# A two-lane hybrid kernel: second attention's products in pieces, identity turns beside the first scores, statistics behind the sum, GpSimd's adds for one lane

## The chip, the cores and the metric

The kernel runs on the eight cores of one Trainium2 chip. Each core works on two of the sixteen sequences. The metric is the device time of the slowest core in microseconds (us). A core has five engines: TensorE (PE in the profile, PEld for its weight loads), VectorE (DVE), ScalarE (ACT), GpSimd (POOL) and SyncE (SP), which here only issues DMAs.

## The reference, cut to what matters

Four residual layers follow each other, for 16 sequences of 512 tokens and 128 features, all in fp32. The second attention (`attn_b`) is where most of the change lies.

```python
x = x + attn_a(layernorm(x))       # 16 heads of 64, causal
x = x + ffn(layernorm(x))          # 8 experts, the best 2 of each token
x = x + attn_b(layernorm(x))       # 16 heads of 8
x = x + ffn(layernorm(x))

def attn_b(x):
    q, k, v = x @ Wq.T + bq, x @ Wk.T + bk, x @ Wv.T + bv
    scores = einsum('bqhd,bkhd->bhqk', q, k) * hd ** -0.5
    attn = softmax(scores * exp(-alpha * abs(i - j)))   # no mask
    return einsum('bhqk,bkhd->bqhd', attn, v) @ Wo.T + bo

def ffn(x):
    gate = two_largest(softmax(x @ Wg + bg)), divided by their sum
    return sum over experts e of gate[e] * (x @ We[e].T + be[e])
```

## The kernel before, in words

The two sequences of a core are two lanes. Every engine walks the same list of slots (`run`): a head, 68 slots of first attention, a tail with the mixture of experts, a head of second attention (12 slots), 68 slots of second attention, and a tail with the last mixture. Lane 1 runs `OFFSET` = 4 slots behind lane 0. The order on each engine is written out by hand by these slot numbers, and semaphores tie the engines together.

A unit of second attention is one head with one tile of 128 queries: 64 units a lane. In the loop of both lanes (`both_b`) each slot does one unit for each lane, in these steps:

- PE multiplies queries by keys into one bank of PSUM (L1355, 64 rows by 512 columns). Three single banks (`single_banks`) serve both lanes, so a score waits until DVE has read the score of three units before.
- DVE multiplies by the decay and takes the row's maximum (L1008).
- POOL subtracts from the maximum (L482).
- PE turns the unit three slots later (`LAG`), in eight transposes (L1370), and ACT takes the exponential (L658) one slot after that.

Every eight units of a lane (`GROUP`), that is every eight slots for a lane and every four for the two together, PE multiplies the values by eight finished units (`values_by_probs_b`, L1322): 16 matmuls of 256 columns in one burst, into the one shared bank O1. This stands behind the slot's scores and turns (`rest_b`, at place `GROUP_AT` = 1). ACT keeps the result two slots later (`keep_group`), and every second group PE turns the four heads (`turn_quad`, L1330) and DVE divides them by the row sums (`normalise_quad`, L987 and L990). The burst waits until the other lane's results have left the bank. In the trace each of these fp32 matmuls has two records, so a burst counts x32; so have the matmuls of `sum_scaled` (L1143).

`keep_clock` (L1190) makes PE turn the identity into a bank that nobody reads: 24 turns ahead of lane 0's first scores (`CLOCK_TURNS`), and 16 before lane 1's heads are turned (`HEAD_TURNS`, in `turn_heads_b`).

Between the layers, DVE adds up the mixture (`finish_mix`, L904) and takes the statistics of the next layernorm (`deviations`, L791, L806, L809), POOL takes the power (L433), DVE normalises (L815), PE transposes (`transpose_input`, L1111) and projects. SP and ACT then stack lane 0's queries and keys by DMA (`stack_rows`, L274), and the first score waits for them.

In a mixture, tiles 0 and 1 are summed by DVE (`mix`, L891) and tiles 2 and 3 are scaled by ACT (L698) and summed on PE against the identity (`sum_scaled`, L1143). Where `POOL_SUMS` is true, tile 2 is summed by POOL instead (`sum_tile`, L455 and L459); in the last mixture that holds for both lanes.

## Time and profile before

| what | us |
|---|---|
| median of 3 runs | 392.16 |
| lowest and highest of them | 391.2 to 393.73 |
| the profiled execution's own time | 392.2 |
| its span, slowest core (core 4) | 390.4 |
| spans of the other cores | 387.9 to 390.1 |

The span runs from the first to the last instruction; 1.8 us of the execution's time lie around it. "Busy" on PE includes the drain of a matmul, so that a PE that is always busy isn't at its peak; what an instruction costs the next one is read from the distance of their starts.

### The profile page before, as it was taken

How to read it: one execution, taken by the hardware profiler on the slowest of the kernel's cores; microseconds unless marked ns; L12 is line 12 of the kernel's file. 1: busy time of each engine (PE TensorE's matmuls, PEld its weight loads, DVE VectorE, ACT ScalarE, POOL GpSimd, SP SyncE). 2: the span in 40 equal slices, each digit the busy share in tenths (PEclk: the TensorE clock that was granted, in tenths of full speed). 3: DMA queues.
4: the chain of work that ended last, by engine and by line, in shares of the span. 5: the costliest groups of instructions: out<-in, count | busy, mean ns of one | idle time of the engine just before them, and what ended most of it. 6: DMA issues, size and time to landing. Idle time of an engine off the chain costs nothing.

```text
span 390.4 us, 10701 instructions; the slowest of 8 cores (387.9 to 390.4 us)
## 1 busy us (share of the span) xinstructions
PE 340.7 (87%) x3708; PEld 251.1 (64%) x3708; DVE 247.0 (63%) x1001; ACT 259.6 (66%) x700; POOL 182.7 (47%) x293
## 2 busy tenths in 40 slices
PE   0587898899889998899899987899999999998993
PEld 0355665666557665665698875666667666766782
DVE  1676655554555455552047795887878878755797
ACT  1349898999999999996203931476767667572382
POOL 2515333433444444444411040898788878772133
PEclk9999899999999999998999999699999999999999
DMA  6830000000000000000000004615114000000001
GB/s 173 234 42 3 0 3 3 1 2 2 3 1 2 3 3 2 2 0 3 2 0 2 0 3 75 121 26 84 26 30 82 6 2 4 2 2 2 1 3 54
DMA packets 11365, 9.78 MB, mean 25 GB/s; under 512 B 2704, under 2 KB 8752, under 8 KB 11312
## 3 DMA queue, kind: packets, MB, share of 16 engines
q1 hardware_dynamic: 9680, 7.86, 10.0%
q10 hardware_dynamic: 1632, 1.25, 1.5%
q8 instruction: 30, 0.49, 0.5%
q14 instruction: 23, 0.19, 0.2%
HBM read 4.38 MB, written 0.52 MB: 13 GB/s over the span
## 4 chain that ended last, share of the span: by engine, by line
PE 65%; DVE 12%; issue 11%; ACT 5%; DMA 4%; POOL 2%; SPq 1%; DVEq 0%; ACTq 0%; POOLq 0%
PE R L1370 9%; PE O L1322 8%; PE O L1218 7%; PE R L1246 7%; PE R L1265 5%; PE O L1103 5%; PE R L1355 5%; PE O L1104 3%; DMA heads_a<-in 3%; PE O L1105 3%; DVE tokens L891 3%; PE R L1304 3%; PE O L1355 2%; ACT units L618 2%; DVE units L931 2%
## 5 line engine op out<-in xcount | busy, mean ns | idle before, releaser
L473 POOL TENSOR_SCALAR units<-units,inverse_sum 128x128 f32<-128x128 f32 (+3 forms) x128 | 66.4, 532 | 98.7 <-DVE inverse_sum L920 98.5
L482 POOL TENSOR_SCALAR units<-units,max_b 128x512 f32<-128x512 f32 x128 | 86.6, 694 | 29.4 <-DVE max_b L1008 29.2
L931 DVE CUSTOM_DVE_ANT_0 units<-R,causal 128x128 f32<-128x128 f32 (+3 forms) x128 | 57.9, 485 | 62.7 <-issue 30.0
L658 ACT ACTIVATE probs_t<-R 128x512 f32<-128x512 f32 x128 | 68.6, 614 | 41.2 <-PE R L1370 40.8
L618 ACT ACTIVATE units<-units,neg_max 128x128 f32<-128x128 f32 (+3 forms) x128 | 72.6, 574 | 5.5 <-DVE neg_max L931 5.5
L1008 DVE CUSTOM_DVE_ANT_0 units<-R,decay 128x512 f32<-128x512 f32 x86 | 56.5, 686 | 14.4 <-issue 11.6
L1370 PE MATMUL R<-ident,units 64*128 64x64 f32 x1024 | 56.2, 230 | 1.4 <-POOL units L482 0.8
L605 ACT ACTIVATE probs_t<-R 128x128 f32<-128x128 f32 (+3 forms) x128 | 49.4, 444 | 6.2 <-PE R L1265 5.9
L1370 PEld LDWEIGHTS R<-ident,units 64*128 64x128 f32 x1024 | 48.7, 142 | 5.5 <-issue 2.1
L1246 PE MATMUL R<-parts 64*128 64x384 f32 (+3 forms) x384 | 48.9, 349 | 0.6 <-ACT probs_t L605 0.5
L1265 PE MATMUL R<-ident,units 64*128 64x64 f32 x640 | 34.2, 229 | 14.0 <-DVE neg_max L931 10.2
L1265 PEld LDWEIGHTS R<-ident,units 64*128 64x128 f32 x640 | 28.9, 141 | 23.0 <-issue 15.0
L1355 PE MATMUL R<-parts 64*128 64x512 f32 x86 | 40.5, 503 | 2.6 <-DMA parts<-heads_a 0.7
L1218 PE MATMUL O<-probs_t,tokens 128*64 128x512 f32 (+3 forms) x256 | 39.3, 450 | 1.5 <-issue 1.5
L1246 PEld LDWEIGHTS R<-parts 64*128 64x128 f32 x384 | 31.2, 189 | 11.2 <-issue 7.5
L1008 DVE CUSTOM_DVE_ANT_0 units<-O,decay 128x512 f32<-128x512 f32 x42 | 28.8, 686 | 8.6 <-issue 8.6
L1322 PE MATMUL O<-probs_t,heads_a 128*32 128x256 f32 x512 | 31.0, 382 | 1.1 <-DVE tokens L990 1.1
L1218 PEld LDWEIGHTS O<-probs_t,tokens 128*64 128x64 f32 x256 | 18.1, 140 | 20.7 <-issue 17.0
L618 ACT ACTIVATION_READ_ACCUMULATOR units<-units,neg_max 128x1 f32 x128 | 27.0, 211 | 0.0
L433 POOL TENSOR_TENSOR rstd<-var_eps,minus_half 128x4 f32<-128x4 f32 x8 | 8.3, 1040 | 38.7 <-DVE var_eps L809 38.7
L1355 PEld LDWEIGHTS R<-parts 64*128 64x128 f32 x86 | 16.4, 198 | 12.3 <-DVE max_b L1008 7.4
L1322 PEld LDWEIGHTS O<-probs_t,heads_a 128*32 128x32 f32 x512 | 16.0, 109 | 12.1 <-issue 3.4
(146 smaller groups left out, 589.1 us busy)
## 6 DMA issues: line engine op xcount, KB each, us to landing
parts<-heads_a SPq DMA_DIRECT2D x58, 64.0 KB, 2.4
heads_a<-in SPq DMA_DIRECT2D x2, 512.0 KB, 10.8
tokens<-in SPq DMA_DIRECT2D x2, 256.0 KB, 6.0
probs_t<-in ACTq DMA_DIRECT2D x2, 256.0 KB, 6.8
probs_t<-in SPq DMA_DIRECT2D x2, 256.0 KB, 9.5
wo_sb<-in SPq DMA_DIRECT2D x1, 512.0 KB, 13.4
out<-tokens SPq DMA_DIRECT2D x4, 128.0 KB, 1.9
decay<-in SPq DMA_DIRECT2D x1, 448.0 KB, 6.8
```

Source lines behind the costliest of these rows:

```text
L473: nc.gpsimd.tensor_scalar(probs_a[l][:, m % P_SLOTS[A], 0:cols], probs_a[l][:, m % P_SLOTS[A], 0:cols], inverse_sum[l][:, m:m + 1], 1.0, A ...
L482: nc.gpsimd.tensor_scalar(logits_b[l][:, m % P_SLOTS[B], :], logits_b[l][:, m % P_SLOTS[B], :], -1.0, max_b[l][:, m:m + 1], ALU.mult, ALU. ...
L618: nc.scalar.activation(probs_a[l][:, e % P_SLOTS[A], 0:cols], probs_a[l][:, e % P_SLOTS[A], 0:cols], ACT.Exp, scale=-1.0, bias=neg_max[l][ ...
L658: nc.scalar.activation(probs_tb[l][:, t // 2 % PT_SLOTS_B, :, P * (i % 2):P * (i % 2) + P].rearrange("p j (a c) -> p a j c", a=2), turned_ ...
L931: nc.vector.tensor_tensor_reduce(out=probs_a[l][:, n % P_SLOTS[A], 0:cols], in0=scores_bank(l, n)[:, 0:cols], in1=causal[:, SEQ - cols:SEQ ...
L1008: nc.vector.tensor_tensor_reduce(out=logits_b[l][:, e % P_SLOTS[B], :], in0=single_bank(l, e), in1=decay[:, first:first + SEQ], scale=1.0, ...
L1218: mm = nc.tensor.matmul(O[l][DK * hh:DK * hh + DK, P * j:SEQ], v_a[l][:, j, DK * (h % V_HEADS):DK * (h % V_HEADS) + DK], probs_t[l][:, h % ...
L1246: mm = nc.tensor.matmul(scores_bank(l, n)[:, 0:cols], q[rows, slot, queries], k[rows, slot, 0:cols], start=(which == 0), stop=(which == 2))
L1265: mm = nc.tensor.transpose(to[:, half, HALF_P * j:HALF_P * j + HALF_P], of[rows, P * j:P * j + P], ident[rows, rows])
L1322: mm = nc.tensor.matmul(shared_bank[ROW * hh:ROW * hh + ROW, HALF * half:HALF * half + HALF], v_b[l][:, j, QUAD * g + hh:QUAD * g + hh + 2 ...
L1355: nc.tensor.matmul(single_bank(l, n), q_stack[l][rows, g, P * i:P * i + P], k_pad[l][rows, 2 * (g % 2) + hh // 2, :], start=True, stop=Tru ...
L1370: mm = nc.tensor.transpose(to[:, half, HALF_P * j:HALF_P * j + HALF_P], of[rows, P * j:P * j + P], ident[rows, rows])
```

## The change

There are five parts.

1. The product burst is cut: `values_by_probs_b` takes one of the four key tiles `j` at a time, and `GROUP_AT` = [1, 1, 1, 2] puts three of them (12 matmuls) where the burst was, and the fourth (4 matmuls) at the end of the next slot. The waits stand before the first piece, and the signal behind the last. The ring of turned units has six places instead of five; the plain queries and keys and the raw heads move in memory to make room.
2. `CLOCK_TURNS` is 10 for lane 0 and 8 for lane 1, where 24 stood behind lane 1's values. While lane 0 is alone (its slots 0, 1 and 2), 4 identity turns follow each score (`LONE_TURNS`). `HEAD_TURNS` falls from 16 to 8.
3. The statistics for second attention are taken right behind the mixture's sum, in the tail's last slot, lane 0's normalising comes one slot earlier on DVE and its transposes one slot earlier on PE.
4. In the first mixture ACT copies the turned gates before it scales, and PE's biases come one slot earlier.
5. In the last mixture POOL adds for lane 0 alone; lane 1's tile 2 goes to PE.

```diff
-PT_SLOTS_B = 5
+PT_SLOTS_B = 6
-POOL_SUMS = [[False, False], [True, True]]
+POOL_SUMS = [[False, False], [True, False]]
-CLOCK_TURNS = 24
-HEAD_TURNS = 16
-GROUP_AT, KEEP_AT, TURN_AT, NORMALISE_AT = 1, 3, 4, 5
-NORMALISE_B_AT = [1, 3]
+CLOCK_TURNS = [10, 8]
+LONE_TURNS = 4
+HEAD_TURNS = 8
+GROUP_AT = [1, 1, 1, 2]
+KEEP_AT, TURN_AT, NORMALISE_AT = 3, 4, 5
+TURN_INPUT_AT = [3, 4]
+NORMALISE_B_AT = [0, 3]
...
+                if k == TAIL_SLOTS[A] - 1:
                     dve.wait_ge(mixed[l], 3)
                     deviations(l, B, 0, stream[l])
...
-            def values_by_probs_b(l, r):
+            def values_by_probs_b(l, r, j):
...
-                for j in range(TILES):
-                    for hh in range(QUAD):
-                        mm = nc.tensor.matmul(shared_bank[...], v_b[l][...], probs_tb[l][...], start=(j == 0), stop=(j == TILES - 1))
-                mm.then_inc(pvb_done[l], 1)
+                for hh in range(QUAD):
+                    mm = nc.tensor.matmul(shared_bank[...], v_b[l][...], probs_tb[l][...], start=(j == 0), stop=(j == TILES - 1))
+                if j == TILES - 1:
+                    mm.then_inc(pvb_done[l], 1)
...
+            def products_b(l, n):
                 m = n - LAG[B]
+                for j, at in enumerate(GROUP_AT):
+                    r, place = divmod(m - GROUP - at, GROUP)
+                    if place == 0 and 0 <= r < GROUPS - 1:
+                        values_by_probs_b(l, r, j)
...
             def step_b(l, n):
                 scores_b([(l, n)] if n < UNITS else [])
+                if n < LAG[B]:
+                    keep_clock(duo[1][:, 1, :], LONE_TURNS)
...
-                    if l == LANES[-1]:
-                        keep_clock(duo[2][:, 0, :], CLOCK_TURNS)
+                    keep_clock(duo[2][:, 0, :], CLOCK_TURNS[l])
```

On PE, in the loop of both lanes, lane 0's first burst with the slots around it stood so (R and O are banks, the last digit is the lane or bank number, `parts` are queries and keys, `units` scores, `heads_a` the values):

```order
L1355 MATMUL R0<-parts0 128x512
L1370 MATMUL R1<-ident,units0 128x64 x8
L1370 MATMUL R1<-ident,units1 128x64 x8
L1355 MATMUL R0<-parts1 128x512
L1322 MATMUL O1<-probs_t0,heads_a0 32x256 x16
L1355 MATMUL O0<-parts0 128x512
L1370 MATMUL R2<-ident,units0 128x64 x8
L1370 MATMUL R2<-ident,units1 128x64 x8
L1355 MATMUL R0<-parts1 128x512
L1355 MATMUL R0<-parts0 128x512
```

and stands now so (line numbers are some lines higher):

```order
L1360 MATMUL R0<-parts0 128x512
L1375 MATMUL R1<-ident,units0 128x64 x8
L1375 MATMUL R1<-ident,units1 128x64 x8
L1360 MATMUL R0<-parts1 128x512
L1326 MATMUL O1<-probs_t0,heads_a0 32x256 x12
L1360 MATMUL O0<-parts0 128x512
L1375 MATMUL R2<-ident,units0 128x64 x8
L1375 MATMUL R2<-ident,units1 128x64 x8
L1360 MATMUL R0<-parts1 128x512
L1326 MATMUL O1<-probs_t0,heads_a0 32x256 x4
L1360 MATMUL R0<-parts0 128x512
```

Four of the sixteen matmuls have moved behind the next slot's two scores and two turns; the tail's last groups keep all sixteen together.

On PE, ahead of lane 0's first units, between lane 1's values and the second unit's turn, stood:

```order
L1184 MATMUL O1<-bv_sb,probs_t1 128x128 x4
L1190 MATMUL R2<-ident 128x128 x24
L1355 MATMUL R0<-parts0 128x512
L1355 MATMUL O0<-parts0 128x512
L1355 MATMUL R0<-parts0 128x512 x2
L1370 MATMUL R2<-ident,units0 128x64 x8
L1355 MATMUL O0<-parts0 128x512
L1370 MATMUL R1<-ident,units0 128x64 x8
```

and now stand 8 turns there, and three times 4 between the scores:

```order
L1188 MATMUL O1<-bv_sb,probs_t1 128x128 x4
L1194 MATMUL R2<-ident 128x128 x8
L1360 MATMUL R0<-parts0 128x512
L1194 MATMUL R1<-ident 128x128 x4
L1360 MATMUL O0<-parts0 128x512
L1194 MATMUL R1<-ident 128x128 x4
L1360 MATMUL R0<-parts0 128x512
L1194 MATMUL R1<-ident 128x128 x4
L1360 MATMUL R0<-parts0 128x512
L1375 MATMUL R2<-ident,units0 128x64 x8
L1360 MATMUL O0<-parts0 128x512
L1375 MATMUL R1<-ident,units0 128x64 x8
```

The ten turns of lane 0 stand further up, between lane 0's values and lane 1's transposes.

On DVE, behind lane 0's mixture sum (`tokens0`, `stats0` are lane 0's, `gates1` lane 1's), stood:

```order
L904 TENSOR_TENSOR tokens0<-tokens0,O0 128x256
L904 TENSOR_TENSOR tokens0<-resid0,O0 128x128 x2
L891 SCALAR_TENSOR_TENSOR tokens1<-heads_a1,gates1,tokens1 128x128 x4
L791 BN_STATS stats0<-tokens0 128x6 x4
L806 BN_AGGR mean_var0<-stats0 128x2 x4
L809 TENSOR_SCALAR var_eps0<-mean_var0 128x4
L891 SCALAR_TENSOR_TENSOR tokens1<-heads_a1,gates1,tokens1 128x128 x4
L815 TENSOR_SCALAR tokens0<-tokens0,mean_var0,rstd0 128x128 x4
L891 SCALAR_TENSOR_TENSOR tokens1<-heads_a1,gates1,tokens1 128x128 x4
L904 TENSOR_TENSOR tokens1<-tokens1,O1 128x256
```

and now:

```order
L908 TENSOR_TENSOR tokens0<-tokens0,O0 128x256
L908 TENSOR_TENSOR tokens0<-resid0,O0 128x128 x2
L795 BN_STATS stats0<-tokens0 128x6 x4
L810 BN_AGGR mean_var0<-stats0 128x2 x4
L813 TENSOR_SCALAR var_eps0<-mean_var0 128x4
L895 SCALAR_TENSOR_TENSOR tokens1<-heads_a1,gates1,tokens1 128x128 x4
L819 TENSOR_SCALAR tokens0<-tokens0,mean_var0,rstd0 128x128 x4
L895 SCALAR_TENSOR_TENSOR tokens1<-heads_a1,gates1,tokens1 128x128 x8
L908 TENSOR_TENSOR tokens1<-tokens1,O1 128x256
```

Lane 0's statistics have moved ahead of four of lane 1's twelve sums, and its normalising stands behind four of them, where it stood behind eight. No other row of DVE changes place in that stretch.

## Rows read from the trace of the kernel before

**Rows 1.** First line of the page.

```profile
span 390.4 us, 10701 instructions; the slowest of 8 cores (387.9 to 390.4 us)
```

**Rows 2.** Busy time by stretch (us, then PE, PEld, DVE, ACT, POOL, clock, DMA).

```profile
251.00:264.17 13.17, 12.69 (x207) 9.57 (x203) 11.54 (x39) 9.82 (x20) 12.34 (x20) 0.91 0.27 45
264.17:327.00 62.83, 60.75 (x1018) 42.73 (x1018) 49.40 (x169) 41.02 (x84) 51.16 (x76) 1.00 0.21 35
```

**Rows 3.** PE in order of time, one interval between two product groups.

```profile
264.17 1.93 PE L1322 MATMUL O<-probs_t,heads_a 128*32 128x256 f32 x32
266.03 0.49 PE L1355 MATMUL R<-parts 64*128 64x512 f32 x1
...
266.71 0.47 PE L1355 MATMUL O<-parts 64*128 64x512 f32 x1
...
266.83 0.47 PE L1355 MATMUL R<-parts 64*128 64x512 f32 x1
...
268.12 0.50 PE L1355 MATMUL O<-parts 64*128 64x512 f32 x1
...
270.50 1.93 PE L1322 MATMUL O<-probs_t,heads_a 128*32 128x256 f32 x32
```

**Rows 4.** DVE in order of time, same interval.

```profile
266.70 0.69 DVE L1008 CUSTOM_DVE_ANT_0 units<-R,decay 128x512 f32<-128x512 f32 x1 [1.36 <-issue]
...
267.36 0.69 DVE L1008 CUSTOM_DVE_ANT_0 units<-O,decay 128x512 f32<-128x512 f32 x1
```

**Rows 5.** POOL in order of time, same interval.

```profile
267.60 5.40 POOL L482 TENSOR_SCALAR units<-units,max_b 128x512 f32<-128x512 f32 x8 [0.95 <-DVE max_b L1008]
```

**Rows 6.** PE in order of time: first, fifth and last product group of the loop.

```profile
257.81 1.93 PE L1322 MATMUL O<-probs_t,heads_a 128*32 128x256 f32 x32
...
284.41 1.93 PE L1322 MATMUL O<-probs_t,heads_a 128*32 128x256 f32 x32 [0.37 <-DVE tokens L990]
...
337.83 1.99 PE L1322 MATMUL O<-probs_t,heads_a 128*32 128x256 f32 x32 [0.39 <-DVE tokens L990]
```

**Rows 7.** PE in order of time, ahead of lane 0's first scores.

```profile
239.69 2.78 PE L1190 MATMUL R<-ident 128*128 128x128 f32 x24
243.16 0.46 PE L1355 MATMUL R<-parts 64*128 64x512 f32 x1 [0.69 <-DMA parts<-heads_a]
```

**Rows 8.** Busy time in two stretches of lane 0's start, columns as in rows 2.

```profile
244.00:246.00 2.00, 1.12 (x11) 0.66 (x10) 2.00 (x6) 0.03 (x1) 0.77 (x2) 1.00 0.91 174
...
248.00:250.00 2.00, 2.00 (x17) 1.35 (x15) 1.93 (x7) 0.60 (x1) 1.66 (x3) 0.50 0.63 102
```

**Rows 9.** DVE in order of time: lane 0's fourth unit.

```profile
246.23 0.69 DVE L1008 CUSTOM_DVE_ANT_0 units<-R,decay 128x512 f32<-128x512 f32 x1
```

**Rows 10.** DVE, then SP's queue, in order of time, ahead of the stacking DMAs.

```profile
236.21 0.69 DVE L973 TENSOR_TENSOR heads_a<-probs_t,heads_a 128x512 fp32r<-128x512 f32 x1
...
236.93 10.36 SPq L274 DMA_DIRECT2D parts<-heads_a  x15
```

**Rows 11.** PE, then DVE, in order of time, at lane 1's turned heads.

```profile
358.46 1.91 PE L1190 MATMUL R<-ident 128*128 128x128 f32 x16
...
359.35 1.28 DVE L815 TENSOR_SCALAR tokens<-resid,mean_var,rstd 128x128 f32<-128x128 f32 x4
```

**Rows 12.** DVE, POOL, then PE, in order of time, in the last mixture.

```profile
374.18 1.13 DVE L891 SCALAR_TENSOR_TENSOR tokens<-heads_a,gates,tokens 128x128 f32<-128x128 f32 x4
...
380.95 1.61 DVE L891 SCALAR_TENSOR_TENSOR tokens<-heads_a,gates,tokens 128x128 f32<-128x128 f32 x2
...
387.01 0.62 DVE L904 TENSOR_TENSOR tokens<-tokens,O 128x256 f32<-128x256 f32 x2
...
381.11 2.76 POOL L455 TENSOR_TENSOR heads_a<-heads_a 128x512 f32<-128x512 f32 x3 [0.76 <-ACT heads_a L698]
...
381.34 0.91 PE L1157 MATMUL O<-be_sb,gates_t 128*128 128x128 f32 x6 [0.26 <-ACT gates_t L705]
...
382.60 1.95 PE L1143 MATMUL O<-heads_a,ident 128*128 128x128 f32 x16
```

More of the change, by code:

```diff
@@ L209, in hybrid_kernel @@
         x_plain_b = [t[:, 0:SEQ] for t in arena]
-        qk_f = [t[:, TB:TB + 2 * SEQ].rearrange("p (a q) -> p a q", a=2) for t in arena]
-        heads_b_t, raw_b = [t[:, 0, :] for t in qk_f], [t[:, 1, :] for t in qk_f]
+        qk_f = [t[:, TB - 2 * SEQ:TB].rearrange("p (a q) -> p a q", a=2) for t in arena]
+        heads_b_t, raw_b = [t[:, 0, :] for t in qk_f], [t[:, 7, :] for t in heads_a]
         heads_b = [t.rearrange("p i (h d) -> p i h d", d=HD) for t in normed]
@@ L715, in mixture @@
                     exponentials(l, stage)
+                if k == SCALE_AT[stage] and stage == A:
+                    transposed_gates(l, stage)
                 if 0 <= k - SCALE_AT[stage] < SCALED_PRODUCTS:
                     scale_product(l, stage, MIXED_PRODUCTS + k - SCALE_AT[stage])
-                if k == SCALE_AT[stage] + 1:
+                if k == SCALE_AT[stage] + 1 and stage == B:
                     transposed_gates(l, stage)
@@ L1306, in project_a @@
                 mm.then_inc(woa_done[l], 1)
-            def values_by_probs_b(l, r):
-                pe.wait_ge(ptb_ready[l], GROUP * (r + 1))
+            def values_by_probs_b(l, r, j):
                 g, half = r // 2, r % 2
-                if r % 2 == l:
-                    if l == 0 and r == 0:
-                        pe.wait_ge(vb_ready[1], 1)
-                    else:
-                        pe.wait_ge(hb_ready[1 - l], (r + l) // 2)
-                else:
-                    pe.wait_ge(ob_ready[1 - l], r + l)
-                for j in range(TILES):
-                    for hh in range(QUAD):
-                        mm = nc.tensor.matmul(shared_bank[ROW * hh:ROW * hh + ROW, HALF * half:HALF * half + HALF], v_b[l][:, j, QUAD * g + hh:QUAD * g + hh + 2, :].rearrange("p h c -> p (h c)"),
-                                              probs_tb[l][:, (QUAD * r + HEAD_ORDER.index(hh)) % PT_SLOTS_B, j, :], start=(j == 0), stop=(j == TILES - 1))
-                mm.then_inc(pvb_done[l], 1)
+                if j == 0:
+                    pe.wait_ge(ptb_ready[l], GROUP * (r + 1))
+                    if r % 2 == l:
+                        if l == 0 and r == 0:
+                            pe.wait_ge(vb_ready[1], 1)
+                        else:
+                            pe.wait_ge(hb_ready[1 - l], (r + l) // 2)
+                    else:
+                        pe.wait_ge(ob_ready[1 - l], r + l)
+                for hh in range(QUAD):
+                    mm = nc.tensor.matmul(shared_bank[ROW * hh:ROW * hh + ROW, HALF * half:HALF * half + HALF], v_b[l][:, j, QUAD * g + hh:QUAD * g + hh + 2, :].rearrange("p h c -> p (h c)"),
+                                          probs_tb[l][:, (QUAD * r + HEAD_ORDER.index(hh)) % PT_SLOTS_B, j, :], start=(j == 0), stop=(j == TILES - 1))
+                if j == TILES - 1:
+                    mm.then_inc(pvb_done[l], 1)
             def turn_quad(l, g):
@@ L1398, in both_b @@
                 for l in LANES:
-                    rest_b(l, n[l])
+                    products_b(l, n[l])
+                    quads_b(l, n[l])
             def turn_heads_b(l):
@@ L1455, in head_b @@
             def head_b(l, k):
-                if k == 4:
+                if k == TURN_INPUT_AT[l]:
                     transpose_input(l, B, 0)
@@ L1461, in head_b @@
                     value_b(l)
-                    if l == LANES[-1]:
-                        keep_clock(duo[2][:, 0, :], CLOCK_TURNS)
+                    keep_clock(duo[2][:, 0, :], CLOCK_TURNS[l])
             def tail_b(l, k):
                 if k == 0:
-                    values_by_probs_b(l, GROUPS - 1)
+                    for j in range(TILES):
+                        values_by_probs_b(l, GROUPS - 1, j)
                 if k == 2:
```

19 lines of the change are left out of this document (8 added, 11 removed).

## Prediction

> **What bounds the kernel now.** I read the stretches first, then each engine in order of time in three places: one interval of the second attention's loop, the start of lane 0's units, and the last mixture. The sum is made against the profiled execution's 392.2 us, whose span is 390.4 [rows 1]; that is the median of the runs shown, 392.16.
>
> In the second attention's loop PE is busy 60.75 of 62.83 us, POOL 51.16, DVE 49.40 and ACT 41.02 [rows 2]. The reader should see that nobody is the bound all the time. Between two product bursts the starts are 6.33 us apart, 264.17 to 270.50 [rows 3]. The burst holds PE for 1.86 us, until the score at 266.03. DVE runs dry behind it: it has stood for 1.36 us when it starts at 266.70, that is 0.67 behind the score [rows 3, 4]. POOL stands for 0.95 us and then works 5.40 us on eight units, 0.675 each [rows 5]. From there DVE sets the pace: the slot behind the burst's took PE only 0.80 us (266.03 to 266.83), the next one 1.29 (to 268.12), since the score at 268.12 waits for DVE to free its bank [rows 3]. So an interval is the burst, plus 0.67, plus some units of DVE at 0.61 to 0.66 each (266.70 to 267.36 is one) [rows 4]. Some intervals are longer, since the burst waits for DVE's normalising of the other lane, as at 284.41 with 0.37 us [rows 6]. There are thirteen bursts in the loop, the first at 257.81 and the last at 337.83: twelve intervals of 6.67 us in the mean [rows 6].
>
> **The pieces.** The 16 matmuls take 1.86 us, 0.116 each; the four that are moved 0.465. If they come where PE would stand, each burst gives back 0.465 us. Where do they come? Call the end of the first piece zero. In the rows the next slot's scores issue at 0 and 0.68, and the slot behind that starts at 0.80 (266.03, 266.71, 266.83) [rows 3]. Its first score shares PE with the tail of the slot before. Now the 4 matmuls follow the second score, which streams for about 0.23: they run from 0.91 to 1.38. The third score issues at 1.38 instead of 0.80, and reaches DVE at 1.38 + 0.67 = 2.05. DVE is through with the first two at 0.67 + 0.66 + 0.61 = 1.94. So DVE loses 0.11, and about 0.03 more at the fourth score, which has the turns ahead of it. The fifth waited until 2.09 for its bank (268.12) and finds its place. I take 0.465 - 0.135 = 0.33 us a burst: 13 x 0.33 = 4.3 us. Bounds: nothing, if the moved piece costs what it saves, and 13 x 0.465 = 6.0. POOL's 5.40 lies under the new 6.0 us of a plain interval, with 0.6 to spare [rows 5]. The intervals that wait for the normalising are the same chain, burst, 0.67 and DVE's units, and win the same. ACT's keeping is two slots behind the burst and one behind the last piece; ACT is busy 41.02 of 62.83, so it isn't late [rows 2]. With six places in the ring no exponential has to wait for the moved piece. The moved heads and queries cost nothing: they are the same instructions.
>
> **Identity turns and lane 0's start.** Ahead of the scores 24 turns take 2.78 us, about 0.116 each, and end at 242.47; PE then stands for 0.69 until the stacking DMA has landed and scores at 243.16 [rows 7]. With 8 turns PE is through at 240.6 and stands for 2.5 us. Each of lane 0's first three scores is then followed by 4 turns, 0.46 us. At the full clock of 2.4 GHz scores follow each other by 0.69: the fourth at 245.2, ready for DVE at 245.9. DVE takes the fourth unit at 246.23 now [rows 9], so this costs nothing. At 1.2 GHz a score with its turns takes twice that, 1.38: the fourth issues at 247.3, DVE has it at 248.0, 1.8 us late. In the rows the clock has fallen in this place already: 0.50 granted, i.e. 1.2 GHz, in 248 to 250, after a stretch of sparse work (PE 1.12 of 2 us in 244 to 246), and POOL is busy 1.66 of 2 us in spite of it [rows 8]. From 251.00 on it is busy 12.34 of 13.17 [rows 2]. So holding the clock gives little, up to 0.34 in these two microseconds and about 0.5 in all, and losing it 3 us earlier costs up to 1.8. Eight cores sit at different points of this, and the slowest counts. I take 0.5 us lost. Bounds: 0.5 gained, 1.8 lost. Lane 0's ten turns (1.16 us) stand where PE waits for lane 1's normalising, and cost nothing.
>
> The Trainium skill ("TensorE: Matmul & The Clock Gate", what's actually happening) says that the slow clock is the default and activity releases it. It speaks against taking 16 turns out of a gap. [...]
>
> **Statistics behind the sum.** Lane 0's chain of statistics, power and normalising ends about 1 us earlier. But DVE does the same instructions between lane 0's sum and its own splitting of lane 0's queries, which ends at 236.9, and SP starts stacking at 236.93 [rows 10]. DVE is full there, so the start of the DMAs doesn't move: nothing, between 0.3 gained and 0.3 lost. The gates' copy ahead of ACT's scaling delays that by one small instruction, and the biases are only moved: nothing.
>
> **Lane 1's heads.** 16 turns from 358.46 take 1.91 us [rows 11]; 8 fewer let the heads be turned some 0.6 earlier. Next is lane 0's normalising on DVE, from 359.35 to 360.63 [rows 11], for which the transposes behind the heads wait as before. I take 0.1 us gained; at most 0.6.
>
> **The last mixture.** Four of DVE's sums take 1.13 us undisturbed (374.18), and two take 1.61 at 380.95, while POOL adds at 381.11: a microsecond lost [rows 12]. With POOL silent for lane 1, DVE is ready for its final sum about 1.4 us before 387.01. But PE now has lane 1's tile 2: 8 more matmuls, and 8 take 1.95 with the drain, 1.8 without (382.60) [rows 12]. Its biases start at 381.34 as before; now they and the two products that are ready take until 383.8, the other two with a bias until 385.8, and with the drain the sum is there at 386.0. DVE's last sum then starts at 386.1 instead of 387.01: 0.9 us gained. Bounds: nothing, if PE is late for another reason, and 1.4.
>
> The Trainium skill ("SBUF — State Buffer", who interferes with whom) says that a DVE instruction with two SBUF inputs and a GpSimd instruction that reads SBUF exclude each other. By that alone all of DVE's loss goes, 1.4 us. The trace agrees for DVE [rows 12], and by my sum PE keeps 0.5 of it.
>
> **Sum.** 392.2 - 4.3 + 0.5 - 0.1 - 0.9 = 387.4 us. This case's own range, by its bounds short of the extremes, is 385.2 to 389.8.
>
> **Rivals.**
>
> A. The pieces buy nothing. The second piece stands before the third score, and DVE is dry then too. For it: PE is busy 97% of the loop [rows 2], so there seems no hole for 0.465 us. Against it: busy counts the drain, and the score at 268.12 waited, 1.29 us behind 266.83 [rows 3]. Only the tail's 1.0 is left, less the 0.5: 391.7.
>
> B. Everything goes to its better bound: the moved piece is wholly hidden, 6.0, the clock holds, 0.5, the tail gives 1.3: 384.4. For it: DVE's loss of 0.135 hangs on 0.1 us of my issue times. Against it: the third score is late by the rows.
>
> C. Slower than before: the clock. With 2.5 us empty instead of 0.69 the clock falls before the first scores, and stays at 1.2 GHz through the first intervals of the loop. An interval at full clock has about 5.6 us of issue on PE (6.33 less 0.75 in which it waited); at half clock that is 11.2, so each one costs 5 us. Since 4.8 is to be gained, it decides from one interval more at the low level on: with two, 387.4 + 10 = 397. For it: the clock is down in this place already, behind sparse work [rows 8]. Against it: under the loop's load it came back, 0.91 in the mean of 251 to 264 and 1.00 from then on [rows 2], and that load doesn't fall.
>
> **Chances.** The forecast 0.65, A 0.15, B 0.15, C 0.05. The range is 384.2 to 390.7: it takes in B and most of the way to A. One per cent, 3.9 us, is about what a measurement of this kernel tells from no change; the bound is 388.2. Of the forecast's share 0.6 lies below it, with B 0.75; same is A's share and the rest, 0.20; slower is C, 0.05.
>
> **What would show it.** The distance between bursts of a plain interval should be about 6.0 instead of 6.33, DVE's idle time behind a burst about 0.9 instead of 1.36, POOL's about 0.6, and the third score 0.58 later behind the burst. The first score should stay at about 243.2 on the slowest core, the slow clock be there or not. In the last mixture POOL should have one row of adds instead of two, and DVE's last sum wait for PE. I am wrong if the plain intervals stay at 6.3, or if the fourth unit of lane 0 reaches DVE over 2 us later than the rows show, or if the clock is low beyond the first burst.

## The result, and the profile after

The kernel after takes 393.69 us in the median (391.33 to 395.26), 392.48 for the kernel before beside it: a ratio of 1.0028, with an interval of 1.0016 to 1.0039. So it is slower by 0.3%, which is little, but clear of the noise. In some executions the cores of one die run at a lower clock and take some per cent longer; the ratios leave these out, and the medians hold them. The forecast was 387.4 with a range to 390.7, and it missed. The profiled execution took 392.94 us, and its slowest core is core 1.

```profile
span 391.1 us, 10725 instructions; the slowest of 8 cores (386.3 to 391.1 us)
```

The 0.7 us between the two spans, core 4 before and core 1 after, is the sum of four stretches, each read from the starts of PE's rows. The first score starts at 242.35 instead of 243.16, which is -0.81 (the cores of the kernel before differ by up to 3 us already when they start the first mixture, ahead of any changed instruction). From there to the first burst it takes 17.72 us instead of 14.65: **+3.07**. From the first burst to the last, fifteen intervals, it takes 96.24 instead of 97.72: **-1.48**. From the last burst to the end, 34.8 instead of 34.9: **-0.1** or less. So the loop gained a third of what was forecast, the start ate twice that, and the end gained next to nothing.

**The loop.** PE in order of time in core 1, the interval that answers to [rows 3]:

```profile
266.33 1.50 PE L1326 MATMUL O<-probs_t,heads_a 128*32 128x256 f32 x24
267.76 0.50 PE L1360 MATMUL R<-parts 64*128 64x512 f32 x1
...
268.44 0.48 PE L1360 MATMUL O<-parts 64*128 64x512 f32 x1
...
268.85 0.64 PE L1326 MATMUL O<-probs_t,heads_a 128*32 128x256 f32 x8
269.42 0.49 PE L1360 MATMUL R<-parts 64*128 64x512 f32 x1
...
272.64 1.50 PE L1326 MATMUL O<-probs_t,heads_a 128*32 128x256 f32 x24
```

The burst is shorter, as it should be: the next slot's score comes 1.43 us behind its start (it was 1.86). The moved piece stands where the prediction had it, behind the second score. But it starts 0.41 us behind that score, where 0.23 of stream was reckoned with, and the third score issues 0.57 us behind the piece's start, where four matmuls in the middle of a burst cost 0.465. So the third score comes 1.66 us behind the first (267.76 to 269.42), where 1.38 was forecast and 0.80 stood before. The interval is 6.31 us instead of 6.33. DVE in the same interval, answering to [rows 4]:

```profile
266.82 0.69 DVE L1012 CUSTOM_DVE_ANT_0 units<-R,decay 128x512 f32<-128x512 f32 x1
...
268.44 0.69 DVE L1012 CUSTOM_DVE_ANT_0 units<-R,decay 128x512 f32<-128x512 f32 x1 [0.93 <-issue]
...
269.10 0.69 DVE L1012 CUSTOM_DVE_ANT_0 units<-O,decay 128x512 f32<-128x512 f32 x1
...
270.09 0.69 DVE L1012 CUSTOM_DVE_ANT_0 units<-R,decay 128x512 f32<-128x512 f32 x1 [0.29 <-issue]
...
270.75 0.69 DVE L1012 CUSTOM_DVE_ANT_0 units<-R,decay 128x512 f32<-128x512 f32 x1
```

DVE's idle time behind the burst fell from 1.36 to 0.93 us, as forecast (ahead of 268.44), and 0.29 came back two units later. From start to start the account closes: the step over the burst is 1.62 us (266.82 to 268.44), 0.44 less than the 2.06 before, and the two steps around the late score are 0.99 and 0.66 (269.10 to 270.09 to 270.75), where a unit takes 0.61 when its score is there. So 0.43 of the 0.44 went again. POOL shows the same two holes where [rows 5] had one of 0.95:

```profile
269.35 1.37 POOL L485 TENSOR_SCALAR units<-units,max_b 128x512 f32<-128x512 f32 x2 [0.63 <-DVE max_b L1012]
271.00 4.05 POOL L485 TENSOR_SCALAR units<-units,max_b 128x512 f32<-128x512 f32 x6 [0.28 <-DVE max_b L1012]
```

**The start.** PE in core 1, answering to [rows 7], then DVE, answering to [rows 9]:

```profile
238.88 1.04 PE L1194 MATMUL R<-ident 128*128 128x128 f32 x8
242.35 0.68 PE L1360 MATMUL R<-parts 64*128 64x512 f32 x1 [2.43 <-DMA parts<-heads_a]
242.96 1.12 PE L1194 MATMUL R<-ident 128*128 128x128 f32 x4
244.01 0.79 PE L1360 MATMUL O<-parts 64*128 64x512 f32 x1
...
247.54 0.79 PE L1360 MATMUL R<-parts 64*128 64x512 f32 x1
```

```profile
248.52 0.69 DVE L1012 CUSTOM_DVE_ANT_0 units<-R,decay 128x512 f32<-128x512 f32 x1 [1.07 <-PE R L1360]
```

Eight turns end at 239.9, PE is empty for 2.43 us, and the scores then follow each other by 1.77 us, each with four turns of 1.12. DVE takes the fourth unit 6.17 us behind the first score; before it was 3.07 (243.16 to 246.23) [rows 7, 9]. The stretches show the clock (the number before the last two):

```profile
240.00:242.00 2.00, 0.00 (x0) 0.00 (x0) 0.46 (x1) 0.00 (x0) 0.00 (x0) 1.00 0.61 101
242.00:244.00 2.00, 1.65 (x5) 0.93 (x5) 0.79 (x3) 0.00 (x0) 0.00 (x0) 0.61 0.86 159
...
254.00:256.00 2.00, 2.00 (x29) 1.79 (x26) 1.54 (x7) 1.60 (x4) 2.00 (x4) 0.50 0.09 14
256.00:258.00 2.00, 1.94 (x34) 1.43 (x33) 2.00 (x7) 1.94 (x5) 1.88 (x3) 0.98 0.00 0
```

PE does nothing in 240 to 242, and from then on 0.50 is granted, 1.2 GHz, until about 256, with PE busy all the time. In the kernel before, the clock was still 1.00 in 244 to 246 [rows 8]. The eight cores of the kernel after differ: from first score to first burst it takes 17.57 to 17.80 us in cores 1, 3 and 5, 16.32 in core 0, 15.1 to 15.3 in two, and 14.3 in cores 2 and 7, which keep the full clock from the first score to the burst. The empty stretch alone doesn't decide: six cores have 2.4 to 2.5 us of it, and in two of them, 2 and 6, the clock is still up behind the first scores. The other two, 4 and 7, had it down further up, so that their turns took longer and left 0.91 and 0.76 us. The slowest core counts.

**The end.** DVE and POOL in the last mixture, answering to [rows 12]:

```profile
375.91 1.14 DVE L895 SCALAR_TENSOR_TENSOR tokens<-heads_a,gates,tokens 128x128 f32<-128x128 f32 x4
...
380.08 2.15 DVE L895 SCALAR_TENSOR_TENSOR tokens<-heads_a,gates,tokens 128x128 f32<-128x128 f32 x4
...
382.68 0.60 DVE L895 SCALAR_TENSOR_TENSOR tokens<-heads_a,gates,tokens 128x128 f32<-128x128 f32 x2
...
387.88 0.42 DVE L908 TENSOR_TENSOR tokens<-tokens,O 128x256 f32<-128x256 f32 x1 [0.71 <-PE O L1147]
```

```profile
378.58 2.97 POOL L458 TENSOR_TENSOR heads_a<-heads_a 128x512 f32<-128x512 f32 x3 [11.71 <-ACT heads_a L700]
```

Lane 1's sums are undisturbed now: two take 0.60 (382.68), not 1.61, and the last sum waits 0.71 us for PE, as forecast. While POOL adds for lane 0, four of DVE's sums still take 2.15 us (380.08) instead of 1.14 (375.91). The Trainium skill ("SBUF — State Buffer", who interferes with whom) has such instructions of DVE and GpSimd exclude each other, and these two rows agree.

What took this gain stands further up. First core 1 around the place where its clock falls, then two microseconds of the experts' first products in it, with 0.50 granted, and the like in core 6, with 1.00:

```profile
362.00:364.00 2.00, 1.48 (x14) 1.32 (x13) 1.53 (x6) 0.43 (x1) 0.00 (x0) 1.00 0.00 0
364.00:366.00 2.00, 2.00 (x12) 1.71 (x13) 1.58 (x11) 0.27 (x1) 0.15 (x1) 0.83 0.01 4
```

```profile
366.00:368.00 2.00, 2.00 (x6) 1.57 (x5) 1.38 (x7) 0.93 (x2) 0.87 (x1) 0.50 0.00 0
```

```profile
364.00:366.00 2.00, 2.00 (x12) 1.40 (x10) 1.39 (x7) 1.80 (x5) 0.70 (x1) 1.00 0.00 0
```

In six of the eight cores the granted clock is down for some 3 us between 354 and 369. In five of the six it falls at one place, 1.2 to 2.0 us behind the start of the last mixture's first products for the gates. These are twelve matmuls of 8 columns each, and PE stands idle ahead of them (0.52 us in core 1, whose gates start at 363.30 and whose clock falls at 365.3). The experts' first products follow and run in part at the low clock, with PE fully busy. Core 6 has the same instructions and the same idle time, and no fall. Last burst to end is 33.5 and 33.6 us in the two cores without it, 34.8 in five of the six with it, and 34.2 in the sixth, where it falls at 354, ahead of the last burst. Before, no core had it, and the stretch took 34.7 to 34.9.

### The profile page after: what moved, and what is told of

Same layout as the page of the kernel before. It is cut to its first block, busy times and chain, and to the rows that moved or that the text cites. A ratio compares the mean times of both kernels' runs of the same rounds, so it can differ in the third digit from the quotient of the medians.

```text
span 391.1 us, 10725 instructions; the slowest of 8 cores (386.3 to 391.1 us)
## 1 busy us (share of the span) xinstructions
PE 345.1 (88%) x3722; PEld 252.6 (65%) x3722; DVE 247.2 (63%) x1001; ACT 262.2 (67%) x700; POOL 180.0 (46%) x289
## 4 chain that ended last, share of the span: by engine, by line
PE 69%; issue 9%; DVE 8%; ACT 6%; DMA 4%; POOL 1%; SPq 1%; DVEq 0%; ACTq 0%; POOLq 0%
PE R L1375 10%; PE O L1326 9%; PE O L1222 7%; PE R L1250 7%; PE R L1269 5%; PE O L1107 5%; PE R L1360 4%; PE O L1108 3%; DMA heads_a<-in 3%; PE O L1109 3%; PE R L1308 3%; PE O L1360 2%; ACT units L620 2%; PE R L1107 2%; DVE units L935 2%
## 5 line engine op out<-in xcount | busy, mean ns | idle before, releaser
L476 POOL TENSOR_SCALAR units<-units,inverse_sum 128x128 f32<-128x128 f32 (+3 forms) x128 | 66.4, 532 | 97.1 <-DVE inverse_sum L924 96.9
L1375 PE MATMUL R<-ident,units 64*128 64x64 f32 x1024 | 60.5, 233 | 0.4 <-POOL units L485 0.4
L1375 PEld LDWEIGHTS R<-ident,units 64*128 64x128 f32 x1024 | 51.9, 143 | 4.1 <-issue 1.8
L1269 PE MATMUL R<-ident,units 64*128 64x64 f32 x640 | 34.0, 228 | 13.8 <-DVE neg_max L935 9.7
L1360 PE MATMUL R<-parts 64*128 64x512 f32 x86 | 41.9, 516 | 3.2 <-DMA parts<-heads_a 2.4
L1269 PEld LDWEIGHTS R<-ident,units 64*128 64x128 f32 x640 | 28.7, 140 | 22.9 <-issue 14.9
L1222 PE MATMUL O<-probs_t,tokens 128*64 128x512 f32 (+3 forms) x256 | 38.0, 438 | 1.6 <-issue 1.6
L1326 PE MATMUL O<-probs_t,heads_a 128*32 128x256 f32 x512 | 33.9, 384 | 1.6 <-DVE tokens L994 1.6
L1222 PEld LDWEIGHTS O<-probs_t,tokens 128*64 128x64 f32 x256 | 17.8, 136 | 19.7 <-issue 15.9
L1326 PEld LDWEIGHTS O<-probs_t,heads_a 128*32 128x32 f32 x512 | 14.0, 109 | 13.6 <-issue 6.7
```

The source lines that it names most:

```text
L476: nc.gpsimd.tensor_scalar(probs_a[l][:, m % P_SLOTS[A], 0:cols], probs_a[l][:, m % P_SLOTS[A], 0:cols], inverse_sum[l][:, m:m + 1], 1.0, A ...
L1222: mm = nc.tensor.matmul(O[l][DK * hh:DK * hh + DK, P * j:SEQ], v_a[l][:, j, DK * (h % V_HEADS):DK * (h % V_HEADS) + DK], probs_t[l][:, h % ...
L1269: mm = nc.tensor.transpose(to[:, half, HALF_P * j:HALF_P * j + HALF_P], of[rows, P * j:P * j + P], ident[rows, rows])
L1326: mm = nc.tensor.matmul(shared_bank[ROW * hh:ROW * hh + ROW, HALF * half:HALF * half + HALF], v_b[l][:, j, QUAD * g + hh:QUAD * g + hh + 2 ...
L1360: nc.tensor.matmul(single_bank(l, n), q_stack[l][rows, g, P * i:P * i + P], k_pad[l][rows, 2 * (g % 2) + hh // 2, :], start=True, stop=Tru ...
L1375: mm = nc.tensor.transpose(to[:, half, HALF_P * j:HALF_P * j + HALF_P], of[rows, P * j:P * j + P], ident[rows, rows])
```

## The experiments

Each kernel's profile gives three distances for each of its eight cores, between starts of PE's rows: from lane 0's first score to the first burst (start), from the first to the last burst (fifteen intervals, loop), and from the last burst to the end of the core's span (end). The last column but one counts the cores with a granted clock below 1 between 345 and 375 us.

| kernel | start | loop | end | low | ratio to before |
|---|---|---|---|---|---|
| before | 14.5-14.8 | 97.7-97.8 | 34.7-34.9 | 0 | |
| after | 14.3-17.8 | 96.2 (96.9) | 33.5-34.8 | 6 | 1.0028 [1.0016, 1.0039] |
| e1_turns24 | 14.3-15.0 | 96.2 | 33.6-34.8 | 7 | 0.9942 [0.9923, 0.9961] |
| e2_nolone | 14.7-14.9 | 96.2 | 33.5-34.8 | 4 | 0.9958 [0.9938, 0.9979] |
| e3_head16 | 14.3-17.8 | 96.2 (97.1) | 33.8-35.1 | 3 | 1.0013 [0.9991, 1.0035] |
| e4_whole | 14.3-17.8 | 97.8 | 33.6-34.8 | 2 | 1.0034 [1.0019, 1.0049] |
| e5_late | 15.2-17.8 | 92.5 (93.2) | 33.5-34.8 | 7 | 0.9937 [0.9913, 0.9961] |
| e6_drop | 15.1-17.8 | 91.6-91.8 | 33.5-34.8 | 1 | one run, 388.24 us |
| e7_pool | 14.5-15.0 | 97.7-97.8 | 33.8-33.9 (35.1) | 1 | 0.9970 [0.9950, 0.9991] |
| e8_all | 14.3-15.0 | 92.5-92.6 | 33.8-35.2 | 5 | 0.9876 [0.9851, 0.9902] |
| e9_half | 14.3-15.0 | 91.7 (92.2) | 33.8-35.1 | 3 | one run, 386.39 us |
| e10_stats | 14.5-14.9 | 97.7-97.8 | 34.7 (36.2) | 1 | 1.0034 [1.0011, 1.0057] |
| e11_only8 | 14.5-14.9 | 97.7-97.8 | 34.4-34.5 (35.7) | 1 | 1.0007 [0.9984, 1.0031] |
| e12_heads0 | 14.3-15.0 | 91.7 (92.1) | 33.5-33.6 (35.9) | 1 | one run, 385.07 us |
| e13_heads40 | 14.3-14.8 | 91.7 (92.4) | 36.4-36.5 (39.0) | 3 | one run, 389.75 us |
| e14_starts | 14.3-17.8 | 97.8 | 34.8-35.1 | 0 | 1.0061 [1.0041, 1.0081] |
| e15_best | 14.3-14.8 | 91.7 (92.1) | 33.5 (36.0) | 2 | 0.9842 [0.9817, 0.9866] |

In brackets behind a distance is the highest value of the few cores that stand apart.

**e1_turns24**, the kernel after with 24 turns again ahead of lane 0's scores:

```diff
-CLOCK_TURNS = [10, 8]
+CLOCK_TURNS = [10, 24]
```

> The changed kernel with 24 turns again behind lane 1's values (10 stay for lane 0), so that PE stands 0.7 us before the first score and not 2.4. Theory S (the empty stretch lets the clock fall before the first scores): from the first score to the first product burst all cores need 14.3 to 15.3 us, none 16 or more, and the median falls by 1.5 to 3 us against the changed kernel, to about 391 us. Rival R (the turns between the scores are what costs, at whatever clock): three cores or so stay at 17 us or more and the median stays at 393.7.

The start fell to 14.3 to 15.0 us in all cores, and the ratio to 0.9942. PE in its core 1:

```profile
238.30 2.78 PE L1194 MATMUL R<-ident 128*128 128x128 f32 x24
241.83 0.46 PE L1360 MATMUL R<-parts 64*128 64x512 f32 x1 [0.75 <-DMA parts<-heads_a]
...
242.81 0.49 PE L1360 MATMUL O<-parts 64*128 64x512 f32 x1
...
244.84 0.50 PE L1360 MATMUL R<-parts 64*128 64x512 f32 x1
```

With 0.75 us empty instead of 2.43, the same scores and turns run at the full clock, 1.00 us apart (241.83 to 244.84 is three of them). That is more than the 0.69 that the prediction took (0.23 for the score, 0.46 for four turns): a score of 64 rows and turns of 128 rows follow each other, as in the loop's moved piece.

**e2_nolone**, after without the turns beside the first scores:

```diff
-LONE_TURNS = 4
+LONE_TURNS = 0
```

> The changed kernel without the 4 turns behind each of lane 0's first three scores; 8 turns stay behind lane 1's values. Theory S: the clock falls before the first scores in most cores, but without turns to do at half rate the first burst comes 14.5 to 15.5 us behind the first score; against the changed kernel the median falls by 1 to 2.5 us. Rival R gives the same here, and differs in the kernel with 24 turns. Rival H (the turns hold the clock up and would be missed): 16 us or more in several cores, and the median rises.

The clock is down for about 10 us in every core, and still the start takes 14.7 to 14.9. So neither half does harm alone: the turns beside the scores did none with 24 turns ahead, and the empty stretch does none without them. What costs 3 us is the gap together with turns that then run at 1.2 GHz between scores for which DVE waits.

**e14_starts**, the kernel before with the start's turns alone (its `step_b` gets the turns behind the scores of slots 0 to 2):

```diff
-CLOCK_TURNS = 24
+CLOCK_TURNS = [10, 8]
+LONE_TURNS = 4
```

> The kernel before with the start's identity turns alone as in the change: 10 and 8 instead of 24 ahead of the scores, 4 behind each of lane 0's first scores; 16 head turns. Theory: start to first burst 17.5 to 17.8 us in some cores (14.5 to 14.8 in before), median +1.5 to +3 us. Theory S expects besides that the low stretch in the tail comes in 3 or more of 8 cores, theory H in 0 or 1. Rival to both (the start's cost comes from the changed heads and statistics around it): start 14.5 to 15 everywhere, median unchanged.

The start is 17.8 in five cores, 16.5 in two and 14.3 in one, and the median rises to 394.41 us, from 391.91, a ratio of 1.0061. So this part alone costs twice what the whole change lost, and the start's changed heads and statistics have no share in it. PE in its slowest core has the same gap and the same distances:

```profile
238.24 1.04 PE L1191 MATMUL R<-ident 128*128 128x128 f32 x8
241.71 0.76 PE L1356 MATMUL R<-parts 64*128 64x512 f32 x1 [2.44 <-DMA parts<-heads_a]
...
246.98 0.79 PE L1356 MATMUL R<-parts 64*128 64x512 f32 x1
```

**e4_whole**, after with the burst in one piece, at its old place:

```diff
-GROUP_AT = [1, 1, 1, 2]
+GROUP_AT = [1, 1, 1, 1]
```

> The changed kernel with the product burst whole again (all four key tiles at place 1). Theory P (the moved piece costs nearly what it saves): the 13 intervals from the first to the fourteenth burst take 86.4 us instead of 85.1, 0.1 us each, and the median rises by 1.3 us. If the forecast's 0.33 us a burst were right and something else had eaten it, they would take 89.4.

The loop went back to 97.8 us, so the pieces are worth 1.6 us in fifteen intervals. The median should have risen by 1.3 us and did not: 393.47 against 393.69. In the profile two cores have the low clock in the end here, and six in the kernel after, which goes the right way; that it makes up for the loop in the median is not shown.

**e5_late** and **e6_drop**: the moved piece one slot later still (at place 3, ACT's keeping at 4), and left out. e6_drop leaves the fourth key tile out of the values' sum in all groups but the last, with a smaller scale in the exponential.

```diff
-GROUP_AT = [1, 1, 1, 2]
-KEEP_AT, TURN_AT, NORMALISE_AT = 3, 4, 5
+GROUP_AT = [1, 1, 1, 3]
+KEEP_AT, TURN_AT, NORMALISE_AT = 4, 4, 5
```

> The changed kernel with the fourth key tile one slot later still (place 3 instead of 2), and ACT keeping the group one slot later (4 instead of 3). Theory P (the piece stands in front of the third score, for which DVE runs dry; each entry into the 128-row products costs PE some 0.28 us beside the matmuls): at place 3 PE has its hole, the intervals without a quad's turn fall to about 5.9 us, and the 13 intervals from the first to the fourteenth burst take 80 to 82 us instead of 85.1; the median falls by 3 to 5 us against the changed kernel. Rival G (POOL or the latency through the engines bounds the interval): they stay within 84.5 to 86.

> The changed kernel without the moved piece: in the seven groups of the loop of each lane the fourth key tile is left out of the products (the tail's groups have it), and the exponential is taken with a scale of -0.01 so that the sums stay above zero. Theory P: intervals without a quad's turn fall from 6.3 to about 5.9 us and the 13 intervals take about 80 us. Rival G: they stay at 84.5 to 86, since something other than PE's order sets them.

Thirteen intervals took 81.05 us with the late piece and 80.8 without one, against 86.4 before and 85.1 after. PE, then DVE, in the slowest core of e5_late:

```profile
264.18 0.64 PE L1326 MATMUL O<-probs_t,heads_a 128*32 128x256 f32 x8
264.75 0.49 PE L1360 MATMUL R<-parts 64*128 64x512 f32 x1
...
266.73 1.50 PE L1326 MATMUL O<-probs_t,heads_a 128*32 128x256 f32 x24
...
272.57 1.50 PE L1326 MATMUL O<-probs_t,heads_a 128*32 128x256 f32 x24
```

```profile
264.23 0.69 DVE L1012 CUSTOM_DVE_ANT_0 units<-R,decay 128x512 f32<-128x512 f32 x1
...
264.84 0.68 DVE L1012 CUSTOM_DVE_ANT_0 units<-O,decay 128x512 f32<-128x512 f32 x1
...
268.84 0.69 DVE L1012 CUSTOM_DVE_ANT_0 units<-R,decay 128x512 f32<-128x512 f32 x1 [0.86 <-issue]
```

The piece costs PE the same 0.57 us (264.18 to 264.75), but DVE works on through it (264.23, 264.84), since it has a score in hand there. In this interval it stands for 0.86 us behind the burst and for nothing else, and the interval is 5.84 us (266.73 to 272.57). Even the intervals that wait for the normalising became shorter: of the first four, 6.74 and 7.17 in the kernel before are 6.58 and 6.74 in e8_all, which has the same late place.

**e3_head16** and **e11_only8**: after with 16 head turns, and before with 8, nothing else changed.

```diff
-HEAD_TURNS = 8
+HEAD_TURNS = 16
```

> The changed kernel with 16 turns again before lane 1's heads. Theory T (with 8 turns the clock falls once in the tail, in five of eight cores): no core is at the low clock behind 350 us, and from the last product burst to the end all cores need 33.6 us; the median falls by 0.5 to 1.2 us. Rival: the turns are on the path and the tail is 0.6 us longer in every core.

> The kernel before with 8 turns instead of 16 ahead of the heads' turning, nothing else. Theory H (the halved turns let the clock fall): the low stretch at 358 to 368 in 5 or more of 8 cores, each with its end about 1.2 us longer than the others; from the last burst to the end 34.7 without it, 35.9 with it; median +0.5 to +1.2 us. Rival S (what decides is where a core's earlier low clock ended, so the start, not the heads): 0 to 2 of 8 cores, as in the kernels whose start is as before, and the median within 0.5 us of before.

With 16 turns three cores of e3_head16 had the low clock, not none, and the end without it was 33.8 us, 0.3 longer than with 8.

**e7_pool**, before with the POOL part alone:

```diff
-POOL_SUMS = [[False, False], [True, True]]
+POOL_SUMS = [[False, False], [True, False]]
```

> The kernel before with one part of the change: POOL adds for lane 0 alone in the last mixture, lane 1's tile 2 goes to PE. By the forecast 0.9 us faster: from the last product burst to the end 33.9 us instead of 34.8 in all cores. Rival: PE's sums are late and nothing is gained, 34.8.

The end is 33.8 to 33.9 us in seven cores instead of 34.7 to 34.9, so the POOL part gives 0.9 to 1.0. In e11_only8 it is 34.4 to 34.5 in seven cores: eight turns fewer give 0.3, and the low clock came in one core of eight only. My theory that the halved turns let it fall was wrong. Two more kernels, both with two pieces late and 24 turns at the start, tested it from the ends. Against e9_half, with its 16, the first has none, and the second has 40:

```diff
-HEAD_TURNS = 16
+HEAD_TURNS = 0
```

> The kernel with two pieces late, the start's 24 turns and the products in pieces, but no turns at all ahead of the heads' turning. Theory H: the low stretch in 7 or 8 of 8 cores. Rival S: about half, 2 to 6 of 8, as with 16 turns. The end without low clock is 33.2 to 33.8 in both.

> The same with 40 turns ahead of the heads' turning, 4.6 us. Theory H: the low stretch in none or one of 8 cores. Rival S: 2 to 6 of 8. The end is 2.0 to 2.9 us longer than with 16 in both, by 24 x 0.116 less what was idle.

Without turns there was one core of eight with the low clock, with 40 there were three. A second profile of the kernel without turns had two. In e15_best, core 5 has it twice, in 347 to 351 and in 357 to 361, and core 1, about 1 us further on in the same work, not at all:

```profile
359.00:361.00 2.00, 2.00 (x6) 1.54 (x5) 1.38 (x7) 1.00 (x2) 0.87 (x1) 0.50 0.00 0
```

```profile
359.00:361.00 2.00, 2.00 (x11) 1.45 (x10) 1.83 (x9) 1.86 (x4) 0.00 (x0) 1.00 0.00 0
```

**e10_stats**, before with the statistics, lane 0's first normalising and its transposes moved ahead:

```diff
-NORMALISE_B_AT = [1, 3]
+NORMALISE_B_AT = [0, 3]
+TURN_INPUT_AT = [3, 4]
...
+                if k == TAIL_SLOTS[A] - 1:
                     dve.wait_ge(mixed[l], 3)
                     deviations(l, B, 0, stream[l])
```

> The kernel before with the statistics, the first normalising and the transposes of lane 0's head of the second stage alone moved ahead, nothing else. Theory: DVE is full between lane 0's sum and its split of the queries, so from the start of the sum to the start of the stacking on SP it stays 12.7 to 12.8 us, and the median stays within 1 us of before. Rival (the chain of statistics is on the path): 11.7 to 12.0 us there and a median 0.7 to 1.0 us lower.

From lane 0's sum to the start of the stacking on SP it took 12.81 us, as before (12.71): that held. The median did not. It was 394.31, a ratio of 1.0034. From the stacking's start to the first score, four cores need 8.4 us and one 7.9, where the kernel before has 6.2 to 7.1 and after 6.2 to 6.3 in every core. PE in core 1 of e10_stats, then of the kernel after:

```profile
235.32 1.09 PE L1112 MATMUL O<-ident,tokens 128*128 128x128 f32 x4 [2.27 <-DVE tokens L815]
237.19 2.05 PE L1180 MATMUL R<-probs_t,bq_sb 128*128 128x512 f32 x2 [0.78 <-ACT probs_t L554]
...
242.45 3.17 PE L1191 MATMUL R<-ident 128*128 128x128 f32 x24
245.55 0.50 PE L1356 MATMUL R<-parts 64*128 64x512 f32 x1
```

```profile
232.21 1.25 PE L1194 MATMUL R<-ident 128*128 128x128 f32 x10
234.32 1.10 PE L1115 MATMUL O<-ident,tokens 128*128 128x128 f32 x4 [0.86 <-DVE tokens L819]
236.20 1.10 PE L1183 MATMUL R<-probs_t,bq_sb 128*128 128x512 f32 x2 [0.78 <-ACT probs_t L556]
```

As lane 0's work on PE ends earlier, the gap ahead of lane 1's transposes grows to 2.27 us (in the kernel before it was 1.22), the clock falls, and lane 1's projections take 2.05 us where they took 1.10. The 24 turns end at 245.6, and the first score stands right behind them with no wait for the DMA. The kernel before shows the same on a smaller scale: four of its cores had the clock down there too, with the gap of 1.22, and they are the ones that took 6.9 to 7.1. In the kernel after, lane 0's ten turns (232.21) fill that gap, which leaves 0.86. In e1_turns24, which has the ten turns, the 24 and the moved statistics, no core had the clock down there, and all took 6.2 to 6.3.

**e8_all**, **e9_half** and **e15_best** put the parts together: one piece late, 24 turns and 16 head turns; the same with two pieces late; the latter without head turns (the kernel of e12_heads0). The edit shown is that of e15_best against the kernel after.

```diff
-CLOCK_TURNS = [10, 8]
+CLOCK_TURNS = [10, 24]
-HEAD_TURNS = 8
-GROUP_AT = [1, 1, 1, 2]
-KEEP_AT, TURN_AT, NORMALISE_AT = 3, 4, 5
+HEAD_TURNS = 0
+GROUP_AT = [1, 1, 3, 3]
+KEEP_AT, TURN_AT, NORMALISE_AT = 4, 4, 5
```

> The change with three of its parts put right together: the fourth piece at the third place instead of the second (keeping one slot later, at 4), 24 identity turns ahead of lane 0's scores as before, 16 turns ahead of the heads as before. Theory P (three independent causes: PE's entry into the products' shape is paid again in a busy slot, an idle gap of 2.4 us ahead of the scores, a low clock behind the halved head turns): start to first burst 14.3 to 15.0 us in all cores, the 13 intervals 81.05, the end behind the last burst 33.8 in most cores, so the median about 386, a ratio to before of 0.984. Rival Q (a gain at one place is given back at the next, since the slowest core is set by the chip's power): above 388.5.

> As the kernel above, with the third piece at the third place too: 8 of 16 matmuls (0.93 us) stay behind the interval's first slot, 8 come late. Theory P (the saving ends where DVE is no longer dry behind the burst, and the late slot's slack, about 0.5 us, is used up by the first moved piece): the 13 intervals take 80.4 to 81.8, about as with one piece. Rival (each moved microsecond is saved in full as long as it stands late): 81.05 less 13 x 0.465 = 75.0.

> The kernel with two pieces late, 24 turns ahead of lane 0's scores, and none ahead of the heads, again, timed. If what decides over the tail's clock is fixed by the kernel, the low stretch comes in 0 to 2 of 8 cores again; if it changes from run to run, in 3 or more. Median 385.5 to 386.5 (one run had 385.1), a ratio to before of 0.983 to 0.986; not above the 387.1 of the version with one late piece, as its loop is 0.8 shorter and its end 0.3.

e8_all had 387.06 us, 1.1 more than expected: start and loop came as said, but five cores had an end of 35.1. In e9_half thirteen intervals took 80.6 us, which is 0.4 below e8_all's 81.05 and not the 6 us of the rival: once DVE is fed, moving more of the burst saves no more. e15_best had 385.92 us (384.94 to 386.58), a ratio of 0.9842, the best of all. It beats both kernels.

## Why the prediction was wrong, point by point

- **The pieces.** This is the term of the sum that was mis-sized: 0.33 us an interval forecast, 0.10 measured (86.42 less 85.1, over thirteen), 1.3 instead of 4.3 us. Nor did all intervals win the same: the plain ones gained 0.02 to 0.15 us, and of those that wait for the normalising every second one gained 0.2 to 0.4, the others nothing (7.17 before and after). The step that failed is "the third score issues at 1.38 instead of 0.80". It issued at 1.66. PE's way from a score of 64 rows into products of 128 rows costs about 0.3 us each time it is taken: 0.18 before the piece starts, and 0.14 in it (sixteen matmuls took 1.86 us, twelve 1.43, four 0.57; each further matmul costs 0.108, and the first something more). So the price per matmul inside a burst did not hold for a burst of its own. The Trainium skill ("TensorEngine Tiling (Array Packing)", key properties) states that changing the tiling mode, not only the tile, drains TensorE. The rows agree with that by the same 0.18 and 0.14 us; a drain as such has no record in them. Without that page, the question was open in the trace of before: its burst's 1.86 us hold one entry of unknown size, and two bursts hold two. That DVE loses what PE is late in this slot was right, and so was the wider reading: one slot later, where a score waited for DVE, the piece is almost free (e5_late, and e6_drop as the bound). The prediction looked at where PE had time, and the change put the piece one slot ahead of that place.
- **The start.** The term was +0.5 with a bound of 1.8, and measured +3.1 in the slowest core. The mechanism was named (turns at 1.2 GHz between the first scores) but its price was too low: 1.38 us from score to score was reckoned, and 1.77 measured, and at the full clock 1.00 for the 0.69 reckoned, where the shapes change in the same way; the fourth unit reached DVE 3.1 us late instead of 1.8. The weight was wrong too. With eight cores drawing from 14.3 to 17.8, the slowest of them gets nearly the full price each time (e14_starts: +2.5 in the median, +2.4 by the ratio), and a value near the middle of the bounds was no forecast for a maximum. The gain at the full clock is there, 0.2 to 0.5 us, in the cores that kept it.
- **The clock as rival C.** It fell at the first scores, about as C says (in four cores within 0.4 us before to 1.9 behind the first one), but C's price, whole intervals of the loop at the low level, did not come: the clock was back at 256 to 258, before the first burst at 260.07. C lost by its extent, not by its cause.
- **The count.** There are sixteen bursts and fifteen intervals; up to 344.23 the prediction's thirteen intervals make 86.42 us, and its last row, 337.83, is the one before. Of the sixteen bursts fourteen are cut, and the sum took thirteen: at its own price it left out 0.3 us.
- **Rival B** hung on the piece being hidden, which gained 1.3 of 6.0 us, and on the start keeping the clock in all cores, which it did in two. **Rival A** came nearest in time (391.7), and partly in reason: the piece does stand before the third score, where DVE is dry. But it gained a third of its share.
- **Statistics.** Zero was right for DVE and SP, 12.8 us from sum to stacking. The reckoning left out PE: alone, this part costs 1.3 us by the ratio, since the clock falls in seven cores around its gap and the 24 turns then end late. Lane 0's ten turns, which "cost nothing" by the prediction, are what makes it free: with them, and 24 turns as before, no core of e1_turns24 pays it.
- **Lane 1's heads.** 0.1 forecast, 0.3 measured in e11_only8.
- **The last mixture.** 0.9 forecast, 0.9 to 1.0 measured in e7_pool (ratio 0.9970), with the wait for PE that was named. In the kernel after, the two gains of the end together, 1.2 us, are those cores' 33.6.
- **The term that was missing.** A fall of the clock in the tail costs 1.2 us in a core, and it took the gain of the end in six of eight. Where it comes is known: of 53 such falls in 47 cores of the seventeen kernels, 41 start 1.2 to 2.7 us behind the first of the gates' products, and 12 start 0.6 to 1.8 us ahead of the last burst; in the 4 us ahead of each of the 53 PE had stood idle for 0.3 to 1.4 us. What decides which cores it takes is open. It isn't the number of head turns: 8 alone, 0, 0 and 40 gave it in 1, 1, 2 and 3 cores. It isn't a slow start: e14_starts has none. It was rare in the six kernels with whole bursts (5 of 48 cores) and frequent in the eleven with a changed loop (42 of 88), but with 1 to 7 of 8 among the latter, and no run isolates what about the loop would do it.

The misses add up: loop 3.0 us, start 2.6, the end 0.9 make 6.5. Less the 0.8 by which core 1 came earlier to its first score, and the 0.2 that the last two intervals gained, that is 5.5, and 392.94 is 5.5 above the forecast.

The gates' copy and the biases of the first mixture were not tried by themselves.

## What to carry to other kernels

A piece cut off a burst pays the burst's entry again when the work around it has another shape; price it by the whole entry, and put it where the consumer has work in hand, which is one place further than where the producer first waits. Filler work that holds the clock belongs in the gap, not between instructions that another engine waits for: if the clock falls in spite of it, the filler costs double at the worst place. And where the slowest of eight cores is the metric, a cost that only some cores pay counts almost in full, while a gain that only some cores get counts for nothing.
